# A four-layer network: maxima six heads ahead, and the far decay of the second softmax layer multiplied on VectorE

## The diff under test

Maxima are computed six heads ahead, and queries are masked seven heads ahead, in both softmax layers. `neg_max` has two buffers, one for each parity of the head group, and VectorE waits for the transposes of the group before the last one. Two of the three groups of next-sequence queries and keys are computed one head earlier. In layer 3 the decay and causal mask of the diagonal 128 x 128 key blocks are split in three bf16 terms and added in the banks by nine matmuls; the decay of the columns beyond is a factor `delta ** -0.25`, which VectorE multiplies onto the exponentials in SBUF, in three pieces of 384, 256 and 128 columns a head, and the products with the values wait for it.

```diff
--- before.py
+++ after.py
@@ -175,12 +175,13 @@
 CHUNKS = [(0, 512, 0), (0, 384, 512), (128, 384, 896)]
 PW = 1280
 
+FAR_AT = [(128, 384), (640, 256), (1152, 128)]
 PV_AT = [(0, 0, 0, 0), (1, 128, 512, 1), (3, 384, 896, 2), (2, 256, 1024, 2)]
 
 RH = 8
 QM = 8
-AHEAD = 5
-MASK_AHEAD = 6
+AHEAD = 6
+MASK_AHEAD = 7
 
 MAX_PARTS = [((3, 0, 512),), ((2, 0, 384),), ((1, 0, 256), (0, 256, 128))]
 MAX_DONE = (1, 2, 4)
@@ -194,7 +195,7 @@
 SORTED_ROWS = -(-SLOTS * TILE // PADS) * PADS
 Y_ROWS = 2 * B * T
 UP_AT = (2, 4)
-QK_AT = {8: 0, 12: 1, 15: 2}
+QK_AT = {7: 0, 11: 1, 15: 2}
 I32 = mybir.dt.int32
 
 
@@ -273,7 +274,7 @@
         vs = sb("vs", [P, 2, NB, 4, 32], F32)
         v_f = sb("v_f", [P, NB, D], F32)
         probs = sb("probs", [P, RH, PW], F32)
-        neg_max = sb("neg_max", [P, NB, 112], F32)
+        neg_max = sb("neg_max", [P, 2, NB, 112], F32)
         u_sb = sb("u_sb", [P, T], F32)
         den = sb("den", [P, NB, 4], F32)
         o_tok = sb("o_tok", [P, NB, D], F32)
@@ -321,7 +322,7 @@
         s = signals(sems, layer, qk_ps=8, qk_hi=8, qk_lo=8, qm=16, v_ps=1, v_f=1, vs=4,
-                    max_ps=48, neg_max=64, maxT=4, max_t=4, qm_max=16, s_ps=48, probs=48, pv=16,
+                    max_ps=48, neg_max=64, maxT=4, max_t=4, qm_max=16, s_ps=48, probs=48, far0=16, far1=16, far2=16, pv=16,
                     u_sb=4, uT_ps=4, den=4, o_tok=4, oT_ps=1, o_T=1, s_ps_out=1, s_tok=1, xnT_ps=1,
                                         xn_b=1, xnT=1, xnT_hi=1, xnT_lo=1)
         f = {k: Signal(sems, f"{k}_{layer}", n, lead=RING + 1) for k, n in
...
@@ -818,7 +819,7 @@
 
                 if h % 4 == 0:
 
-                    dve.wait_ge(s["maxT"].sem, s["maxT"].now(k, h // 4))
+                    dve.wait_ge(s["maxT"].sem, s["maxT"].now(k, h // 4 - 1))
                 for part, pieces in enumerate(MAX_PARTS):
                     dve.wait_ge(s["max_ps"].sem, s["max_ps"].now(k, 3 * h + part + 1))
                     dve.sem_inc(passed, 1)
@@ -826,8 +827,16 @@
                     for i, lo, n in pieces:
                         dve.tensor_tensor_reduce(src[:, lo:lo + n], src[:, lo:lo + n],
                                                  g["causal_q"][:, T - n:T], -1.0, 3e38, ALU.add,
-                                                 ALU.min, neg_max[:, i, 96 + h:97 + h])\
+                                                 ALU.min, neg_max[:, h // 4 % 2, i, 96 + h:97 + h])\
                             .then_inc(s["neg_max"].sem, 1)
+
+            def far(k, h, c):
+
+                at, n = FAR_AT[c]
+                dve.wait_ge(s["probs"].sem, s["probs"].now(k, 3 * h + c + 1))
+                row = probs[:, h % RH, at:at + n]
+                dve.tensor_tensor(row, row, g["far"][:, 0:n], ALU.mult)\
+                    .then_inc(s["far%d" % c].sem, 1)
 
             def normalise(k, gr):
 
@@ -856,6 +865,9 @@
             def body(b, prev, cur, nxt):
                 for h in range(H):
                     hh = h + AHEAD
+                    if power_law and (cur if h else prev):
+                        for c in range(3):
+                            far(b - (h == 0), (h - 1) % H, c)
                     if cur if hh < H else nxt:
                         neg_maxima(b + hh // H, hh % H, hh // H)
                     if h % 4 == 0 and cur:
@@ -1039,7 +1051,7 @@
                 out = turn(k - ahead, parts, "maxT", ahead, gr, 0)
                 pe.wait_ge(s["neg_max"].sem, s["neg_max"].now(k, 16 * gr + 16))
                 for i in range(NB):
-                    last = pe.transpose(out[0:112, i * P:(i + 1) * P], neg_max[:, i, :],
+                    last = pe.transpose(out[0:112, i * P:(i + 1) * P], neg_max[:, gr % 2, i, :],
                                         g["ident"][:, :])
                 last.then_inc(s["maxT"].sem, 1)
 
@@ -1048,33 +1060,17 @@
                 gr = h // 4
                 pe.wait_ge(s["qm_max"].sem, s["qm_max"].now(b, h + 1))
                 blocks = [(0, 0, 0, T), (1, 1, 0, T - P), (2, 3, 0, 256), (2, 2, 256, 256)]
-                if not power_law:
-
-                    for c, at, n in ((0, 0, P), (1, 0, P), (2, P, 2 * P)):
-                        pe.wait_ge(s["probs"].sem, s["probs"].now(b, 3 * (h - 1) + c + 1))
-                        pe.matmul(bank[c][:, at:at + n], g["ident_bf"][:, :],
-                                  g["causal_k"][:, 0:n], start=True, stop=False,
-                                  skip_group_check=True)
+                for c, at, n in ((0, 0, P), (1, 0, P), (2, P, 2 * P)):
+                    pe.wait_ge(s["probs"].sem, s["probs"].now(b, 3 * (h - 1) + c + 1))
+                    for m, near in enumerate(g["near"] if power_law else (g["causal_k"],)):
+                        pe.matmul(bank[c][:, at:at + n], g["ident_bf"][:, :], near[:, 0:n],
+                                  start=m == 0, stop=False, skip_group_check=True)
                 for c, kb, lo, n in blocks:
-                    if power_law and kb != 2:
-                        pe.wait_ge(s["probs"].sem, s["probs"].now(b, 3 * (h - 1) + c + 1))
                     last = pe.matmul(bank[c][:, lo:lo + n], k4[:, gr, kb * P:(kb + 1) * P],
-                                     qm[:, h % QM, T - n:T], start=power_law and lo == 0,
-                                     stop=not power_law, skip_group_check=True)
-                    if not power_law and kb != 3:
+                                     qm[:, h % QM, T - n:T], start=False, stop=True,
+                                     skip_group_check=True)
+                    if kb != 3:
                         last.then_inc(s["s_ps"].sem, 1)
-                if power_law:
-                    for c, kb, lo, n in blocks:
-
-                        at = 0 if kb == 3 else P
-                        pe.matmul(bank[c][:, lo:lo + n], g["ident_r"][:, :],
-                                  g["decay_hi"][:, at:at + n], start=False, stop=False,
-                                  skip_group_check=True)
-                        last = pe.matmul(bank[c][:, lo:lo + n], g["ident_r"][:, :],
-                                         g["decay_lo"][:, at:at + n], start=False, stop=True,
-                                         skip_group_check=True)
-                        if kb != 3:
-                            last.then_inc(s["s_ps"].sem, 1)
 
             def times_values(k, gr, n):
 
@@ -1085,7 +1081,10 @@
                     if gr == 1:
                         pe.wait_ge(s["o_T"].sem, s["o_T"].before(k, 1))
                 kb, q0, at, c = PV_AT[n]
-                pe.wait_ge(s["probs"].sem, s["probs"].now(k, 3 * (4 * gr + 3) + c + 1))
+                if power_law and kb != 3:
+                    pe.wait_ge(s["far%d" % c].sem, s["far%d" % c].now(k, 4 * gr + 4))
+                else:
+                    pe.wait_ge(s["probs"].sem, s["probs"].now(k, 3 * (4 * gr + 3) + c + 1))
                 for j in range(4):
                     last = pe.matmul(bank[6 + gr % 2][32 * j:32 * j + 32, q0:T],
                                      vs[:, gr % 2, kb, j, :],
@@ -2088,14 +2087,15 @@
 
 
 
-def decay_table():
+def decay_tables():
 
 
     k, q = np.arange(P)[:, None], np.arange(T)[None, :]
     delta = (q - k).astype(np.float64)
-    t = np.where(delta > 0, -0.25 * np.log(np.maximum(delta, 1.0)) * np.sqrt(HD), 0.0)
-    t = np.where(delta < 0, NEG, t)
-    return np.concatenate([np.zeros((P, P)), t], 1).astype(np.float32)
+    near = np.where(delta > 0, -0.25 * np.log(np.maximum(delta, 1.0)) * np.sqrt(HD), 0.0)
+    near = np.where(delta < 0, NEG, near)[:, 0:P]
+    far = np.maximum(delta, 1.0)[:, P:] ** -0.25
+    return np.concatenate([near, near], 1).astype(np.float32), far.astype(np.float32)
 
 
 def constants():
...
@@ -2161,19 +2162,19 @@
-    g["decay_hi"] = sb("decay_hi", [P, P + T], F32R)
-    g["decay_lo"] = sb("decay_lo", [P, P + T], F32R)
+    g["far"] = sb("far", [P, T - P], F32)
+    g["near"] = [sb(f"near{n}", [P, 2 * P], BF16) for n in range(3)]
...
@@ -2205,10 +2206,15 @@
             dve.tensor_copy(g["upto"][:, :], raw_tri[:, :])
             dve.tensor_scalar(g["after"][:, :], raw_tri[:, :], -1.0, 1.0, ALU.mult, ALU.add)
             dve.tensor_copy(g["causal_k"][:, :], raw[:, :])
-            dve.tensor_copy(g["decay_hi"][:, :], raw_dec[:, :]).then_inc(narrowed, 1)
+            dve.tensor_copy(g["near"][0][:, :], raw_dec[:, 0, :]).then_inc(narrowed, 1)
             dve.wait_ge(narrowed, 1)
-            dve.tensor_tensor(g["decay_lo"][:, :], raw_dec[:, :],
-                              g["decay_hi"][:, :].bitcast(F32), ALU.subtract)
+            dve.tensor_tensor(raw_dec[:, 1, :], raw_dec[:, 0, :], g["near"][0][:, :],
+                              ALU.subtract).then_inc(narrowed, 1)
+            dve.wait_ge(narrowed, 2)
+            dve.tensor_copy(g["near"][1][:, :], raw_dec[:, 1, :]).then_inc(narrowed, 1)
+            dve.wait_ge(narrowed, 3)
+            dve.tensor_tensor(g["near"][2][:, :], raw_dec[:, 1, :], g["near"][1][:, :],
```

(10 more changed lines are left out.)

## What the kernel has to compute

```python
def power_law_mask(n, decay_scale):          # decay_scale = 0.25
    i, j = jnp.arange(n)[:, None], jnp.arange(n)[None, :]
    delta = (i - j).astype(jnp.float32)
    decay = jnp.where(delta > 0, -decay_scale * jnp.log(jnp.maximum(delta, 1.0)), 0.0)
    return jnp.where(j > i, -jnp.inf, decay)
Q, K, V = (proj(Wq, bq), proj(Wk, bk), proj(Wv, bv))
scores = jnp.einsum('bhnd,bhmd->bhnm', Q, K) / jnp.sqrt(jnp.float32(dk))   # dk = 8
scores = scores + power_law_mask(N, DECAY_SCALE)[None, None]
attn = jax.nn.softmax(scores, axis=-1)
out = jnp.einsum('bhnm,bhmd->bhnd', attn, V)
```

## Baseline

| | us |
|---|---|
| median of 3 runs | 2608.64 |
| lowest, highest | 2604.13, 2610.21 |
| the profiled execution's own time | 2605.25 |
| span of the profiled execution | 2603.3 |
| TensorE matmul busy | 2098.8 (81%) |
| VectorE busy | 1667.0 (64%) |
| ScalarE busy | 1073.6 (41%) |
| GpSimd busy | 1004.5 (39%) |
| attention stage of layer 1 (712 to 1173) | 461 |
| attention stage of layer 3 (1818 to 2396) | 578 |

### One profiled run, no edit

The page is one execution under the profiler, slowest core; times in us unless marked ns, Lnnn a source line. Parts: engine busy times, 40 slices in busy tenths (PEclk is TensorE's granted clock), DMA queues, the critical chain, the costliest instruction groups (busy, mean ns, idle before and its releaser), DMA issues. The chain is left out here.

```text
span 2603.3 us, 46545 instructions
## 1 busy us (share of the span) xinstructions
PE 2098.8 (81%) x12590; PEld 1609.6 (62%) x12591; DVE 1667.0 (64%) x4422; ACT 1073.6 (41%) x2211; POOL 1004.5 (39%) x1101
## 2 busy tenths in 40 slices
PE   3888878787688888889945777766898989898994
PEld 2565555554556656568944565645776666676994
DVE  5777777777776666764556777776555555554444
ACT  2333333333255555555532323221444444444663
POOL 2222323321345555453542334333434444342444
PEclk8998898889599999999976787875999999999997
DMA  7100000001000000002230000010000000000223
GB/s 254 67 0 0 0 0 0 0 0 45 35 10 10 11 9 10 10 11 68 75 99 14 0 0 0 0 53 35 8 11 7 10 7 10 7 10 21 65 71 124
DMA packets 43039, 76.06 MB, mean 29 GB/s; under 512 B 8950, under 2 KB 32374, under 8 KB 41974
## 3 DMA queue, kind: packets, MB, share of 16 engines
q1 hardware_dynamic: 29500, 52.97, 6.1%
q0 software_dynamic: 9216, 19.94, 2.3%
q10 hardware_dynamic: 4224, 2.10, 0.3%
HBM read 52.96 MB, written 35.00 MB: 34 GB/s over the span
## 5 line engine op out<-in xcount | busy, mean ns | idle before, releaser
L827 DVE CUSTOM_DVE_ANT_0 psum<-psum,causal_q 128x512 f32<-128x512 f32 (+3 forms) x1024 | 474.3, 522 | 301.7 <-PE psum L1033 275.8
L563 ACT ACTIVATE probs<-psum 128x384 f32<-128x384 f32 (+1 forms) x768 | 347.8, 526 | 241.0 <-PE psum L1073 158.9
L447 POOL TENSOR_SCALAR qm<-q,head_mask 16x512 fp32r<-16x512 f32 x256 | 175.3, 695 | 511.0 <-ACT q L542 275.2
L1033 PE MATMUL psum<-k,qm 96*128 96x256 f32 (+2 forms) x1024 | 235.1, 344 | 46.6 <-DVE neg_max L827 31.0
L494 POOL DMA_INDIRECT y_rows<-probs,to_row x160 | 154.5, 966 | 196.3 <-ACT probs L632 168.3
L1033 PEld LDWEIGHTS psum<-k,qm 96*128 96x128 f32 x1024 | 176.7, 194 | 84.2 <-issue 21.9
L1061 PE MATMUL psum<-qm,k 128*128 128x256 f32 (+2 forms) x1024 | 227.7, 344 | 0.0
L438 POOL TENSOR_SCALAR qm<-q,head_mask 96x512 fp32r<-96x512 f32 x256 | 178.7, 701 | 95.6 <-DVE q L795 81.6
L1061 PEld LDWEIGHTS psum<-qm,k 128*128 128x128 f32 x1024 | 174.4, 191 | 29.7 <-issue 15.4
L1090 PE MATMUL psum<-probs,vs 128*32 128x512 f32 (+3 forms) x2048 | 190.8, 446 | 0.0
L1523 ACT ACTIVATE silu<-psum 128x512 f32<-128x512 f32 x136 | 81.2, 597 | 224.4 <-PE psum L165 222.7
(11 more groups left out here) (264 smaller groups left out, 4886.0 us busy)
## 6 DMA issues: line engine op xcount, KB each, us to landing
xs<-sorted SPq DMA_DIRECT2D x84, 144.0 KB
probs<-y_rows SPq DMA_DIRECT2D x32, 256.0 KB, 4.2
wup<-l_wup SPq DMA_DIRECT2D x2, 2048.0 KB, 8.1
wdn<-l_wdn SPq DMA_DIRECT2D x2, 2048.0 KB, 8.0
y_rows<-probs,to_row POOLq DMA_INDIRECT x160, 2.2
stage<-l_wup SPq DMA_DIRECT2D x17, 128.0 KB, 2.3
x_res<-L_attn_x ACTq DMA_DIRECT2D x8, 256.0 KB, 7.2
sorted<-tok,place POOLq DMA_INDIRECT x128, 2.3
```

The source lines that it names most:

```text
L447: pool.tensor_scalar(qm[96:112, h % QM, :], q4[96:112, gr, :].bitcast(F32), g["head_mask"][96:112, h:h + 1], 1.0, ALU.mult, ALU.mult).then ...
L563: act.activation(probs[:, h % RH, at:at + n], bank[c][:, lo:lo + n], ACT.Exp, scale=float(HD) ** -0.5).then_inc(s["probs"].sem, 1)
L827: dve.tensor_tensor_reduce(src[:, lo:lo + n], src[:, lo:lo + n], g["causal_q"][:, T - n:T], -1.0, 3e38, ALU.add, ALU.min, neg_max[:, i, 96 ...
L1033: last = pe.matmul(out[:, lo:lo + n], qm[0:96, h % QM, i * P:(i + 1) * P], k4[0:96, gr, 0:n], start=lo == 0, stop=True, skip_group_check=True)
```

## On the chip

Run time went down by 3.1%.

The changed kernel takes 2528.06 us (median of 4 runs, 2525.28 to 2529.68) against 2609.43 us: a ratio of 0.969, 95% interval 0.9673 to 0.9708. It is 81 us faster; the forecast was 2495 us, 114 us faster.

The account below looks back on a forecast made before the run. The prediction took TensorE to bound both softmax stages. It summed 88 us saved in the second and 30 us in the first to 118 us, less a few for a longer prologue: 2495 us, range 2460 to 2540.

Parts of the forecast that it names:

- Layer 1, 30 us forecast: First softmax stage: transposes no longer wait for VectorE's last maximum, 45 us, of which 30 taken; the rest returns as bank waits.
- The lookahead in layer 3, 42 us forecast: Second softmax stage: maxima six heads ahead remove the transposes' wait for VectorE's last maximum, 42 us scaled to the stage.
- TensorE's saving by bf16 terms, 83 us forecast: Second softmax stage: nine bf16 matmuls (0.6 us) replace eight decay matmuls (1.28 us); net 0.65 us a head, 128 heads, 83 us.
- VectorE's added work, 128 us forecast: Second softmax stage: multiplying 768 columns a head costs VectorE about 1.0 us, 128 us in all, giving 444 us of work.
- the allowance for the two engines' coupling: Second softmax stage: TensorE's 453 us and VectorE's 444, coupled through three rotating banks, overlap incompletely; stage about 490 us.
- The forecast's way to a slower kernel: Second softmax stage: multiplications hold VectorE 2 us a head, stage some 620 us, program near 2620 us; slower given 0.04.

## Looking back

### Why the prediction was right in direction and range, and 33 us too low

The main cause of the measured outcome is the lookahead. With the maxima six heads ahead and the decay left as it was, the kernel took 2530.0 us; the whole change took 2528.1; the decay change without the lookahead took 2608.2, where the kernel before took 2605.5 beside it. The decay exchange, the larger part of the diff, brought nothing that can be measured in the order in which it was built: with the lookahead in place it shortened layer 3's stage by 59 us through TensorE's smaller work, and VectorE's multiplications took 62 us back.

- **Layer 1, 30 us forecast: right.** The transposes of the maxima waited 45.8 us for the last maximum of their group before, and 10.5 us after; the stage is 32.6 us shorter. The forecast kept 15 us back for new waits at the banks. The products of the maxima do wait more for their banks, 5.9 us where it was 0.7.
- **The lookahead in layer 3, 42 us forecast: right by itself.** Alone it makes the stage 49.7 us shorter, and the wait falls from 43.9 to 8.4 us. With the multiplications added the wait is 28.3 us, as VectorE then runs late and uses up most of the head that it was put ahead.
- **TensorE's saving by bf16 terms, 83 us forecast: 73 us of TensorE's busy time, 59 us of the stage.** In a head of the changed kernel the nine bf16 matmuls hold TensorE 0.66 us, where the eight fp32r matmuls held it 1.28. With the lookahead in both, the stage has 519 us of matmuls and takes 527.8 us with the fp32r matmuls, and has 445 and takes 468.8 with the bf16 ones and no multiplications.
- **VectorE's added work, 128 us forecast, 143 measured: nearly right.** VectorE is busy 460 us, against 444 in the sum. A head's three multiplications take 1.08 us undisturbed, and 1.34 us on average, as they are stretched where GpSimd works beside them (below): some 33 us in 128 heads (an estimate from these two).
- **The step that failed is the allowance for the two engines' coupling.** The forecast took TensorE's 453 us (the old stage less 83 and 42) and VectorE's 444 and put layer 3's stage 37 us above the first, at 490. It took 530.8 us, 78 above. The 453 us held matmuls of 524 - 83 = 441 us, so that the forecast stage had 49 us in which TensorE was idle. Measured were 474 us of matmuls and 57 us idle: 33 of the missing 41 us are matmuls that took longer, for which the forecast had no term, and 8 are idle time. They took longer only with the multiplications. When these were left out the stage was 62 us shorter, at 468.8: the same matmuls were busy 445 us, near the forecast, at a granted clock of 1.00 and not 0.96, and TensorE was idle 24 us. By the clock alone 445 us become some 464 (an estimate, 445 / 0.96); the other 10 us are not explained by any run.
- **What the order of the work has in it.** With the same multiplications put behind the maxima in three heads of four, the stage took 510.2 us, 20.6 us less; the matmuls were busy 461 us at a clock of 0.99. So the order, the waits and the clock are not separate sums.
- **The turn from one sequence to the next.** VectorE has a gap of about 2 us there, 10.9 us in five of them. Before it had longer ones, 23.7 us in five, for which TensorE did not wait. Now the value products wait for VectorE behind the gap, up to 2.8 us. Part of this is there whatever VectorE does at that place: when it only gave the signal that the products wait for, and multiplied nothing, these waits were still 8.1 us.
- **TensorE no longer holds the stage by its amount of work.** With six of the nine bf16 matmuls left out, it was busy 39 us less and the stage was 11 us shorter; the program took 2526.9 us.
- **The forecast's way to a slower kernel was multiplications that hold VectorE 2 us a head. It came in one head of nine only.** Of the 120 heads of layer 3's stage whose three multiplications stand as one row in the trace, 76 took 1.08 to 1.10 us, 31 took 1.4 to 1.9, and 13 took 1.97 to 2.48. Each of the longer ones had multiplications of GpSimd's beside it for 0.48 us or more, and none of the short ones had them for more than 0.52.

What stays open: behind the better order the multiplications still cost 41 us (510.2 against 468.8): 15 us of longer matmuls and 26 us of idle TensorE. How these divide among the amount of VectorE's work, TensorE's lower clock and the contention with GpSimd is not shown; no run took GpSimd's work away or held the clock.

### What to carry to other kernels

Moving work from the busiest engine to one with slack can give nothing once both are near nine tenths of the stage, as here: compare the new busy times, and if they come within a few per cent of each other, allow for a stage well above either, here 531 us over 474 and 460. The same work in a better order was worth 19 us by the medians (2511 us against 2530 without the exchange), so the order is worth trying before the exchange is given up. Half of the multiplied columns cost only 15.5 us of the 62, which points to a split that leaves the second engine slack; that kernel left the other half of the far decay out, and none was built in which TensorE adds it. A wait for the last item of a group, on an engine with slack, is cheap to remove by one more step of lookahead (76 us here, at no extra work), and new work on that engine is better put behind what others wait for: that order was 17 us faster here.

### What the runs showed of the hardware

VectorE's multiplications with both inputs in SBUF and GpSimd's multiplications, whose input is in SBUF too, can stretch each other where they meet. In layer 3 of the changed kernel three multiplications took 1.08 us at 2050.12, where GpSimd ran nothing, 1.09 us beside an indirect DMA that GpSimd issues, and 1.50 us beside a GpSimd multiplication that itself took 1.03 us and not 0.70. In one head they took 2.48 us, beside an indirect DMA of 1.46 us and two of GpSimd's multiplications. VectorE's rows, then GpSimd's:

```profile
1869.07 2.48 DVE L838 TENSOR_TENSOR probs<-probs,far 128x384 f32<-128x384 f32 x3
...
2042.83 1.09 DVE L838 TENSOR_TENSOR probs<-probs,far 128x384 f32<-128x384 f32 x3
...
2045.86 1.50 DVE L838 TENSOR_TENSOR probs<-probs,far 128x384 f32<-128x384 f32 x3
...
2050.12 1.08 DVE L838 TENSOR_TENSOR probs<-probs,far 128x384 f32<-128x384 f32 x3
```

```profile
1868.55 1.46 POOL L455 DMA_INDIRECT sorted<-tok,place  x1 [0.30 <-issue]
1870.05 1.36 POOL L439 TENSOR_SCALAR qm<-q,head_mask 96x512 fp32r<-96x512 f32 x2
...
2042.68 1.03 POOL L455 DMA_INDIRECT sorted<-tok,place  x1 [0.16 <-PE psum L1069]
...
2045.03 0.70 POOL L439 TENSOR_SCALAR qm<-q,head_mask 96x512 fp32r<-96x512 f32 x1
2046.19 1.03 POOL L439 TENSOR_SCALAR qm<-q,head_mask 96x512 fp32r<-96x512 f32 x1 [0.46 <-PE psum L1069]
```

Over the stage, GpSimd's multiplication of the maxima rows took 810 ns on average, and 695 ns without VectorE's multiplications. The Trainium skill, page "SBUF — State Buffer", section "Who interferes with whom", says that a VectorE instruction with two SBUF inputs contends with a GpSimd instruction that reads SBUF. For GpSimd's multiplications the trace agrees: 1.50 us beside one, and 1.08 without.

TensorE's granted clock in layer 3's stage was 1.00 with the old decay, at five and at six heads ahead, and 1.00 with the multiplications left out. It was lower in every run with multiplications: 0.98 with half of them, 0.99 with all of them behind the maxima, 0.96 in the changed kernel, 0.95 with one bf16 term for three, and 0.94 at five heads ahead. The sum of idle time does not settle it: TensorE was idle 54 us at 1.00 before and 57 us at 0.96 after.

It fell in single stretches. Below are three falls of the changed kernel, each with the 4 us ahead of it (columns as before). In the first and the last of these TensorE had waited 2.8 us for the multiplications at the turn of a sequence, and was busy for 1.16 and 1.28 us. In the stretch behind, at 0.57, most of the time was granted 1.2 GHz and not 2.4. Behind the turn at 2058, with 1.86 us of work, no fall followed.

```profile
1987.00:1991.00 4.00, 1.16 (x8) 0.46 (x11) 1.77 (x3) 1.53 (x4) 3.49 (x5) 1.00 0.12 41
1991.00:1995.00 4.00, 4.00 (x23) 2.53 (x16) 3.59 (x14) 0.86 (x2) 0.17 (x2) 0.57 0.00 0
...
2058.00:2062.00 4.00, 1.86 (x13) 0.59 (x12) 1.94 (x4) 1.66 (x4) 3.49 (x5) 1.00 0.12 41
2062.00:2066.00 4.00, 3.80 (x31) 2.27 (x28) 3.97 (x14) 1.36 (x3) 1.08 (x2) 1.00 0.00 0
...
2083.00:2087.00 4.00, 2.45 (x17) 1.23 (x15) 3.97 (x15) 1.36 (x3) 0.22 (x1) 0.96 0.00 0
2087.00:2091.00 4.00, 3.66 (x21) 3.34 (x21) 2.38 (x11) 1.40 (x3) 1.59 (x3) 0.61 0.00 0
...
2127.00:2131.00 4.00, 1.28 (x7) 0.72 (x6) 1.78 (x3) 1.85 (x4) 3.49 (x5) 1.00 0.12 40
2131.00:2135.00 4.00, 3.88 (x21) 2.06 (x22) 3.97 (x15) 0.21 (x1) 0.53 (x1) 0.57 0.01 1
```

The nine bf16 matmuls of a head took 0.83 us at the full clock and 1.49 us behind the fall at 2087:

```profile
2072.43 0.83 PE L1066 MATMUL psum<-near,ident_bf 128*128 128x128 bf16 x9
...
2088.23 1.49 PE L1066 MATMUL psum<-near,ident_bf 128*128 128x128 bf16 x9
```
